# Packed transfers, fewer vector operations in the time mix, and one pair of expert banks in three passes of a macaron block

## What was changed

The host packs inputs by partition, so that each transfer moves one contiguous run for each partition, and the small inputs share transfers; the first batch of `x` is loaded in two halves, by two queues, and the output leaves in the packed form too. In the time mix the two differences `d1` and `d2` become one difference `q`, from which two ReLUs on ScalarE make the two exponents. The reciprocal is taken of the product of two denominators, and GpSimd forms the two cross products that it is multiplied with. The last sum of the channel mix moves from VectorE to GpSimd, with its factor 0.5 put into the value weights once. The passes (0, 3), (1, 0) and (1, 1) of the MoE use one pair of expert banks for all tiles, and the channel mix owns the other pair from the end of the pass (0, 2) to the start of the pass (1, 2). The ReLU values of the channel mix get four slots where there were two. The orders of all engines are rearranged (left out here).

```diff
-PAIRED = {(f, b) for f in range(2) for b in range(BATCHES)}
-BEFORE, AFTER = (0, 3), (1, 0)
+PAIRED = {(0, 0), (0, 1), (0, 2), (1, 2), (1, 3)}
+BEFORE, AFTER = (0, 2), (1, 2)
...
-            sp.dma_start(dst[:, 0], xin[:, 0]).then_inc(s_x[0], 16)
-            sp.dma_start(wgate[:, :], w_gate).then_inc(s_wg, 16)
-            sp.dma_start(bgate[:, :], b_gate).then_inc(s_wg, 16)
+            half = TOK // 2
+            sp.dma_start(X[:, 0:half], x[:, 0:half]).then_inc(s_x[0], 16)
+            sp.dma_start(cons[:, :], consts).then_inc(s_con, 16)
...
-                dve.scalar_tensor_tensor(d[:, o:o + TOK], PP[:, 0:TOK], decay[:, 0:1], PP[:, 1:TOK + 1],
-                                         ALU.add, ALU.subtract).then_inc(a["d1"], 1)
-
-            def att_d2(b):
-                dve.tensor_tensor(d[:, o:o + TOK], ps_hk[:, :], PP[:, 1:TOK + 1], ALU.subtract).then_inc(a["d2"], 1)
+                dve.scalar_tensor_tensor(slot(q, b), PP[:, 0:TOK], decay[:, 0:1], ps_hk[:, :],
+                                         ALU.add, ALU.subtract).then_inc(a["q"], 1)
...
+            def att_dd(b):
+                dve.wait_ge(a["new"], b + 1)
+                dve.tensor_tensor(dd[:, :], nd[:, TOK:TOK + TOK // 2], nd[:, TOK + TOK // 2:2 * TOK], ALU.mult).then_inc(a["dd"], 1)
+
             def att_recip(b):
-                dve.reciprocal(rden[:, :], nd[:, hi]).then_inc(a["recip"], 1)
+                dve.reciprocal(rdd[:, :], dd[:, :]).then_inc(a["recip"], 1)
...
-                dve.tensor_tensor(att[:, :], nd[:, lo], rden[:, :], ALU.mult).then_inc(a["att"], 1)
+                dve.tensor_tensor(grp(att[:, :], TOK // 2), grp(cross[:, :], TOK // 2),
+                                  rdd[:, :].unsqueeze(1).to_broadcast([C, 2, TOK // 2]), ALU.mult).then_inc(a["att"], 1)
...
-            def att_out(b):
-                dve.scalar_tensor_tensor(seq(X1, b), rkv[:, :], 0.5, xs[:, :], ALU.mult, ALU.add).then_inc(a["out"], 1)
...
+            def att_relu_q(b):
+                act.wait_ge(a["q"], b + 1)
+                act.activation(qq[b % 2][:, lo], slot(q, b), ACT.Relu, scale=-1.0)
+                act.activation(qq[b % 2][:, hi], slot(q, b), ACT.Relu).then_inc(a["relu_q"], 1)
...
-                act.activation(de[:, o:o + 2 * TOK], d[:, o:o + 2 * TOK], ACT.Exp).then_inc(a["exp_d"], 1)
+                act.activation(de[:, o:o + 2 * TOK], qq[b % 2][:, :], ACT.Exp, scale=-1.0).then_inc(a["exp_d"], 1)
...
+            def halve_wfv():
+                pool.wait_ge(s_wa, 16)
+                pool.tensor_tensor(wfv[:, :], wfv[:, :], halves[:, 0:1].to_broadcast([C, HC * C]), ALU.mult).then_inc(s_half, 1)
...
+            def att_cross(b):
+                pool.wait_ge(a["new"], b + 1)
+                for h in range(2):
+                    o, p = h * TOK // 2, TOK + (1 - h) * TOK // 2
+                    pool.tensor_tensor(cross[:, o:o + TOK // 2], nd[:, o:o + TOK // 2], nd[:, p:p + TOK // 2],
+                                       ALU.mult).then_inc(a["cross"], 1)
...
+            def att_out(b):
+                pool.wait_ge(a["xs"], b + 1)
+                pool.wait_ge(a["rkv"], b + 1)
+                pool.tensor_tensor(seq(X1, b), rkv[:, :], xs[:, :], ALU.add).then_inc(a["out"], 1)
```

More of the change, by code:

```diff
@@ L45, in macaron_kernel @@
         X1 = sb("X1", C, BATCHES * TOK)
[L47 to L51, removed]
+        cons = sb("cons", C, E + NV + C)
+        bias = sb("bias", 1, E * C + E)
+        ln0_b = sb("ln0_b", C, 2 * C)
+        watt = sb("watt", C, (5 + 2 * HC) * C)
+        wgate, vec, ident = cons[:, 0:E], cons[:, E:E + NV], cons[:, E + NV:E + NV + C]
+        bexp, bgate = bias[:, 0:E * C], bias[:, E * C:E * C + E]
+        w0b, b0b = ln0_b[:, 0:C], ln0_b[:, C:2 * C]
+        wfk, wfv = watt[:, 5 * C:(5 + HC) * C], watt[:, (5 + HC) * C:(5 + 2 * HC) * C]
         ones = sb("ones", C, NV)
@@ L100, in macaron_kernel @@
         PP = sb("PP", C, TOK + 1)
-        d = sb("d", C, 2 * 2 * TOK)
+        q = sb("q", C, 2 * TOK)
+        qq = [sb(f"qq_{s}", C, 2 * TOK) for s in range(2)]
         de = sb("de", C, 2 * 2 * TOK)
@@ L109, in macaron_kernel @@
         nd = sb("nd", C, 2 * TOK)
-        rden = sb("rden", C, TOK)
+        dd = sb("dd", C, TOK // 2)
+        rdd = sb("rdd", C, TOK // 2)
+        cross = sb("cross", C, TOK)
         att = sb("att", C, TOK)
@@ L362, in _ @@
             for _ in range(WARM_UP):
-                pe.matmul(ps_o[:, :], decay_w[:, 0:C], decay_w[:, :], start=True, stop=True)
-            pe.wait_ge(s_id, 16)
+                pe.matmul(ps_o[:, :], zeros[:, 0:C], zeros[:, :], start=True, stop=True)
+            pe.wait_ge(s_con, 16)
             fold_gate()
@@ L377, in _ @@
             moe_transpose(0, 1, 3)
+            moe_lo(0, 0, 1)
+            moe_logits(0, 1)
             moe_hi(0, 0, 0)
             moe_hi(0, 0, 1)
[L380 to L387, removed]
             moe_transpose(0, 2, 0)
             moe_transpose(0, 2, 1)
-            moe_hi(0, 1, 2)
             moe_transpose(0, 2, 2)
             moe_transpose(0, 2, 3)
+            moe_hi(0, 0, 2)
+            moe_lo(0, 0, 2)
+            moe_hi(0, 0, 3)
+            moe_lo(0, 0, 3)
+            moe_hi(0, 1, 0)
             moe_lo(0, 1, 0)
             moe_logits(0, 2)
+            moe_hi(0, 1, 1)
             moe_lo(0, 1, 1)
+            moe_hi(0, 1, 2)
+            moe_lo(0, 1, 2)
             moe_transpose(0, 3, 0)
@@ L415, in _ @@
             att_k(0)
-            att_v(0)
-            moe_lo(0, 3, 0)
             moe_hi(0, 2, 3)
             moe_hi(0, 3, 0)
+            moe_lo(0, 3, 0)
+            att_v(0)
+            moe_hi(0, 3, 1)
             moe_lo(0, 3, 1)
-            moe_hi(0, 3, 1)
-            moe_lo(0, 3, 2)
             moe_hi(0, 3, 2)
+            att_r(0)
             att_hT(1, 0)
             att_hT(1, 1)
+            att_hT(1, 2)
+            att_hT(1, 3)
+            att_k(1)
             moe_hi(0, 3, 3)
-            att_hT(1, 2)
+            moe_lo(0, 3, 2)
+            att_o(0)
+            att_v(1)
             moe_lo(0, 3, 3)
[L429 to L432, removed]
             att_h2T(0, 0)
@@ L454, in _ @@
             att_v(2)
-            att_hT(3, 0)
             att_h2T(1, 0)
             att_h2T(1, 1)
+            att_h2T(1, 2)
+            att_hT(3, 0)
+            att_h2T(1, 3)
             att_hT(3, 1)
             att_hT(3, 2)
-            att_h2T(1, 2)
             att_hT(3, 3)
-            att_h2T(1, 3)
             att_r(2)
             att_k(3)
+            moe_transpose(1, 0, 0)
+            moe_transpose(1, 0, 1)
+            moe_transpose(1, 0, 2)
+            moe_transpose(1, 0, 3)
             att_kf(1, 0)
@@ L467, in _ @@
             att_kf(1, 1)
+            moe_logits(1, 0)
+            att_kv(1, 0)
             att_kf(1, 2)
@@ L597, in moe_stats @@
                     dve.wait_ge(a["out"], b + 1)
+                elif t == 2 and f == 0 and b == 0:
+                    dve.wait_ge(s_xb, 16)
                 stats_of(f"m{f}", SRC[f], b, t, moe[f]["stats"])
@@ L993, in _ @@
+            att_sumA(0)
+            att_stats(2, 3)
+            moe_combine(0, 3, 0, 3)
             att_aggr(2)
             att_veps(2)
-            att_sumA(0)
+            att_sumB(0)
             att_shift2(1)
-            moe_combine(0, 3, 2, 1)
+            moe_combine(0, 3, 1, 0)
             att_e2v(0)
             att_old(0)
+            moe_combine(0, 3, 1, 1)
+            att_new(0)
             att_shift(2)
-            att_new(0)
+            att_dd(0)
+            moe_combine(0, 3, 1, 2)
@@ L1016, in _ @@
             att_stats3(0, 3)
-            att_stats2(2, 3)
+            moe_combine(0, 3, 2, 0)
             att_aggr3(0)
             att_veps3(0)
+            moe_combine(0, 3, 2, 1)
+            att_stats2(2, 0)
+            moe_combine(0, 3, 2, 2)
+            att_ev(1)
+            att_shift3(0)
+            moe_combine(0, 3, 2, 3)
+            att_stats2(2, 1)
+            att_e2v(1)
+            att_stats2(2, 2)
+            att_sumA(1)
+            moe_combine(0, 3, 3, 0)
+            att_stats2(2, 3)
+            moe_combine(0, 3, 3, 1)
             att_aggr2(2)
+            moe_combine(0, 3, 3, 2)
+            att_veps2(2)
+            att_xk2(0)
             att_stats(3, 0)
-            moe_combine(0, 3, 3, 2)
+            moe_combine(0, 3, 3, 3)
+            att_sumB(1)
+            att_shift2(2)
             att_stats(3, 1)
-            att_veps2(2)
-            moe_combine(0, 3, 3, 3)
-            att_shift3(0)
-            att_max(1)
             att_stats(3, 2)
+            att_old(1)
             att_stats(3, 3)
-            att_d2(1)
+            att_new(1)
+            att_dd(1)
             att_aggr(3)
-            att_d1(1)
             att_veps(3)
-            att_z(1)
-            att_shift2(2)
-            att_xk2(0)
-            att_ev(1)
-            att_sumB(1)
-            att_sumA(1)
-            att_e2v(1)
-            att_old(1)
+            att_recip(1)
             att_shift(3)
```

(274 more changed lines are left out.)

535 lines of the change are left out of this document (231 added, 304 removed).

## The computation

```python
x = x + 0.5 * moe(layernorm(x))          # 8 experts, the best 2 by softmax gate, renormalised
x = x + rwkv(layernorm(x))
x = x + 0.5 * moe(layernorm(x))

def rwkv(x):
    x = ln(x, ln0);  h = ln(x, ln1);  xx = time_shift(h)
    k, v, r = (mix(h, xx, tm) @ W.T for tm, W in ((tmk, Wk), (tmv, Wv), (tmr, Wr)))
    att = wkv(-exp(time_decay), time_first, k, v)      # a scan over the tokens, kept stable by a running maximum:
    #   p = max(pp, u + k);    y = (exp(pp-p)*aa + exp(u+k-p)*v) / (exp(pp-p)*bb + exp(u+k-p))
    #   p2 = max(pp + w, k);   aa, bb = exp(pp+w-p2)*aa + exp(k-p2)*v, exp(pp+w-p2)*bb + exp(k-p2);   pp = p2
    x = x + (sigmoid(r) * att) @ Wo.T
    h2 = ln(x, ln2);  xk2, xr2 = mix(h2, time_shift(h2))
    return x + sigmoid(xr2 @ Wfr.T) * (square(relu(xk2 @ Wfk.T)) @ Wfv.T)    # the channel mix, 512 hidden
```

## Where the time went without the edit

| what | before |
|---|---|
| median of 3 runs | 177.64 us (176.87 to 179.04) |
| profiled execution, its own time | 177.82 us |
| its span | 175.8 us, mean granted TensorE clock 0.961 |
| TensorE (PE) busy | 152.2 us, 87% |
| VectorE (DVE) busy | 150.4 us, 86% |
| ScalarE (ACT) busy | 117.3 us, 67% |
| GpSimd (POOL) busy | 93.4 us, 53% |
| share of the chain that ended last | PE 53%, DVE 27%, ACT 9%, issue 5%, POOL 4% |

### Profiler output for the unedited kernel

How to read it: one execution, slowest core, us unless ns; L and a number is a source line. 1 busy time by engine, 2 the same in 40 slices (tenths; PEclk the granted TensorE clock), 3 DMA queues, 4 the chain that set the end, 5 groups by cost and what they waited for, 6 DMA issues and landing times.

```text
span 175.8 us, 2451 instructions
## 1 busy us (share of the span) xinstructions
PE 152.2 (87%) x582; PEld 83.3 (47%) x582; DVE 150.4 (86%) x560; ACT 117.3 (67%) x295; POOL 93.4 (53%) x154
## 2 busy tenths in 40 slices
PE   6999999989861980989975989899979999999990
PEld 2536545534321330454743455747857764545430
DVE  1659899999999999899999999999777468887982
ACT  3345898764893932889558668966686757986670
POOL 1223899996996698404640005200341605998994
PEclk9999999999999696599997899999999999999999
DMA  4850000000000000000000000000000000011021
GB/s 146 250 204 2 0 0 6 0 4 0 0 0 0 0 0 0 0 2 4 0 0 2 0 0 0 0 4 0 2 0 4 0 0 0 2 60 52 10 75 47
DMA packets 5730, 3.83 MB, mean 22 GB/s; under 512 B 595, under 2 KB 5075, under 8 KB 5716
## 3 DMA queue, kind: packets, MB, share of 16 engines
q1 hardware_dynamic: 5282, 3.09, 5.9%
q10 hardware_dynamic: 434, 0.59, 1.0%
HBM read 2.64 MB, written 1.05 MB: 21 GB/s over the span
## 4 chain that ended last, share of the span: by engine, by line
PE 53%; DVE 27%; ACT 9%; issue 5%; POOL 4%; POOLq 0%; ACTq 0%; DVEq 0%
PE bank L283 10%; PE bank L264 9%; DVE acc L674 7%; PE bank L348 5%; PE bank L296 4%; PE bank L363 4%; PE bank L297 3%; PE bank L357 3%; DVE stats_a L561 3%; PE bank L245 2%; DVE rden L793 2%; PE bank L329 2%; ACT de L1300 2%; DVE mv_a L567 2%; PE bank L236 2%
## 5 line engine op out<-in xcount | busy, mean ns | idle before, releaser
L1275 ACT ACTIVATE prod<-bank,gate 128x128 f32<-128x128 f32 x128 | 36.1, 376 | 8.7 <-PE bank L283 7.7
L283 PE MATMUL bank<-wexpf,xnT 128*128 128x512 f32 x64 | 33.5, 614 | 1.8 <-ACT prod L1275 1.8
L674 DVE SCALAR_TENSOR_TENSOR acc<-bank,gate,acc 128x128 f32<-128x128 f32 x96 | 33.1, 345 | 1.6
L264 PE MATMUL bank<-wexpf,xnT 128*128 128x512 f32 x64 | 33.8, 613 | 0.7 <-DVE acc L674 0.7
L1592 POOL TENSOR_TENSOR pair<-prod 128x256 f32<-128x256 f32 x32 | 23.1, 726 | 16.4 <-ACT prod L1275 16.0
L1571 POOL TENSOR_TENSOR rstd_a<-veps_a,mhalf 128x4 f32<-128x4 f32 x12 | 13.0, 1085 | 22.8 <-DVE veps_a L729 16.3
L1571 POOL TENSOR_TENSOR rstd_m<-veps_m,mhalf 128x4 f32<-128x4 f32 x8 | 8.2, 1030 | 27.9 <-DVE veps_m L606 27.6
L348 PE MATMUL bank<-xk,wfk 128*128 128x512 f32 x32 | 17.0, 613 | 1.3 <-ACT rl L1344 1.3
L283 PEld LDWEIGHTS bank<-wexpf,xnT 128*128 128x128 f32 x64 | 11.3, 193 | 12.6 <-issue 8.4
L1249 ACT ACTIVATE xn<-X,shift_m,rstd_m 128x128 f32<-128x128 f32 x32 | 14.1, 489 | 4.0 <-DVE shift_m L574 4.0
L264 PEld LDWEIGHTS bank<-wexpf,xnT 128*128 128x128 f32 x64 | 11.3, 195 | 11.7 <-issue 8.2
(11 more groups left out here) (118 smaller groups left out, 307.8 us busy)
## 6 DMA issues: line engine op xcount, KB each, us to landing
X<-in_x_in SPq DMA_DIRECT2D x4, 256.0 KB, 5.0
y_out<-X SPq DMA_DIRECT2D x3, 256.0 KB, 2.3
wexp<-in_w_exp ACTq DMA_DIRECT2D x2, 256.0 KB, 3.8
watt<-in_w_att SPq DMA_DIRECT2D x1, 320.0 KB, 5.8
wfk<-in_w_ffn_k SPq DMA_DIRECT2D x1, 256.0 KB, 6.2
wfv<-in_w_ffn_v SPq DMA_DIRECT2D x1, 256.0 KB, 7.0
y_out<-X SPq DMA_DIRECT2D x4, 64.0 KB, 1.6
ident<-in_ident ACTq DMA_DIRECT2D x1, 64.0 KB, 2.7
```

Of the source, the lines that this page charges most:

```text
L264: pe.matmul(expert_banks(f, b, t)[0][:, :], slot(xnT, b, t * C, C), wexpf[:, 0:HALF * C], start=True, stop=True).then_inc(m["lo"], 1)
L283: pe.matmul(expert_banks(f, b, t)[1][:, :], slot(xnT, b, t * C, C), wexpf[:, HALF * C:E * C], start=True, stop=True).then_inc(m["hi"], 1)
L674: dve.scalar_tensor_tensor(mine, expert_banks(f, b, t)[0][:, e * C:(e + 1) * C], gates_of(gate, b)[:, t * E + e:t * E + e + 1], mine if e ...
L1275: i = act.activation(prod[:, o:o + C], expert_banks(f, b, t)[1][:, e * C:(e + 1) * C], ACT.Copy, scale=gates_of(gate, b)[:, t * E + HALF + ...
```

## A guess before measuring

It took VectorE to set the pace from 20 to 120 us and TensorE to be full after about 130 us. Terms: 177.6 - 8 - 2 - 1 + 1 = 167.6; predicted 167.5 us, range 161 to 174.5.

## Timing with the edit

Faster: a run takes 4.1% less time than it did.

| what | before | after |
|---|---|---|
| median | 177.25 us (4 runs) | 170.34 us (4 runs, 169.8 to 170.54) |
| ratio after / before | | 0.9587, 95% interval 0.9514 to 0.966 |
| profiled execution, its own time | 177.82 us | 170.18 us |
| its span | 175.8 us | 168.4 us |
| mean granted TensorE clock in it | 0.961 | 0.950 |

The kernel is 4.1% faster (1 - 0.9587), which is 6.9 us of the medians against the 10.1 us that were forecast. The span fell by 7.4 us: TensorE is idle 6.4 us less and busy 1.0 us less.

A forecast was written before the change was run, and what follows sets the result against it.

The forecast's parts named there:

- two smaller gains: Besides the first-stage gain: 2 us from TensorE standing less at low clock, 1 us from the transfers at the start.
- VectorE time in the first stage: From 20 to 120 us, where VectorE sets the pace: 10.8 us leave it over four batches, 8 shorten the stage.
- Two us from TensorE standing less at low clock: With smaller gaps in its work, TensorE stands less at low granted clock (0.85, 0.84 in two early stretches): 2 us gained.
- One us from the transfers: At the start: transfers feed it 1 us sooner at best, since warm-up matmuls hold TensorE until 8 us.
- The bank split as what fills TensorE's middle: The single bank pair lets the second MoE begin before the channel mix ends, filling TensorE's middle; no size of its own.
- One us for GpSimd and ScalarE: GpSimd takes two products and a sum per batch, ScalarE two ReLUs; both have slack in the middle: 1 us charged.
- The strongest rival, one bank pair exposing 10 us of matmuls: Three one-pair passes: twelve tiles each expose 0.86 us; with 3 us GpSimd lateness about 181 us; slower by over 2%: 0.05.

## Review

### Why the prediction was right, and which of its terms were not

The predicted 167.5 us (its terms add up to 167.6) missed the measured 170.34 us by 2.8 us, inside its range of 161 to 174.5 us. The main cause of the gain was named: before, VectorE was busy 97.1 of the 100 us from 20 to 120 us and fed TensorE late, and the change takes 10.2 us off VectorE (150.4 to 140.2 us). With the old arithmetic (two differences, the full reciprocal, the last sum on VectorE) put back in the new kernel the time was 178.83 us, so the whole gain of 6.9 us hangs on it. Of two smaller gains that the sum counted, 3 us together, little or nothing shows.

- **VectorE time in the first stage: right in cause, and about right in size.** The prediction let 8 of 10.8 us count and charged 1 us for the engines that get the work. The old arithmetic put back cost 8.2 to 8.5 us, with that charge and any effect of the clock in it. With the full reciprocal alone put back it was 174.25 us. Four useless reciprocals of 1.74 us each on VectorE cost 5.2 to 5.6 us in the time mix and 1.0 to 1.4 us in the second MoE (1.8 to 2.0 us at a like TensorE clock): VectorE's time is dear where it is full and cheap where TensorE is. At the early price, 0.74 to 0.8 us for each, the 10.2 us come to 7.6 to 8.2 us, an estimate by another way that agrees.
- **Two us from TensorE standing less at low clock: this step failed.** The mean granted clock went from 0.961 to 0.950 in the profiled executions, and TensorE's busy time fell only by 1.0 us. The holes in TensorE's work became smaller, but there are still holes: it was busy 7.17 us from 60 to 70 us and 7.21 us from 80 to 90 us, and the clock was 0.83 and 0.84 there, a mix of 1.2 and 2.4 GHz. A hole and a low clock do not always fall together: with the old arithmetic put back TensorE was busy only 5.52 us from 60 to 70 us, at 1.00. And the clock was worth little here: the run of the new kernel at 0.989 was only 0.4 to 0.7 us faster than those at 0.95.
- **One us from the transfers: this step failed.** The prediction called it the best case and counted it in full. The statistics of batch 0 start at 4.32 us, as before (4.31), though the packets fell from 5730 to 2465. TensorE's first expert matmul starts 0.45 us sooner, by an earlier end of its warm-up, and the first combine 1.1 us later (17.94 for 16.88 us), by VectorE's new order.
- **The bank split as what fills TensorE's middle: half right.** The split lets three passes of the experts do with one pair of PSUM banks, so that the second MoE can begin before the channel mix ends. It fills nothing by itself. With the split, the transfers and the new order, but the old arithmetic, the second MoE's first expert matmul started at 110.99 us (117.81 before), and yet the time was 0.5% above the kernel before (interval 0.02 to 0.93%), and TensorE was idle 14.2 us between 40 and 110 us, against 15.2 before and 8.9 with the whole change.
- **One us for GpSimd and ScalarE: not measured by itself, and far too little in the old order.** The prediction took their slack in the middle as given, though GpSimd was already busy 9.16 us from 60 to 70 us. In the old order, with the old banks, the new arithmetic made the kernel slower, 186.32 us where it stood in the old places and 180.87 us with a few places mended. In the first of the two VectorE waited 4.8 us for ScalarE's exponents and 4.7 us for GpSimd's new sum; in the second it still waited 3.1 us for those exponents (0.3 before), and GpSimd was full (10.00 of 10 us) from 60 to 70 us. Perfetto Trace Analysis in the Trainium skill (section Optimizing Scalar/DVE Operations) warns that moving work between VectorE and GpSimd might not help, as they share a port to SBUF. Both kinds of outcome are in these runs, a gain in the one order and a loss in the other, and the losing runs show waits for results above all.
- **The strongest rival, one bank pair exposing 10 us of matmuls: it shows, but smaller and elsewhere.** VectorE's waits for a refilled bank grew from 3.2 to 8.8 us, but 7.6 us of them lie between 126 and 144 us, where the channel mix gave TensorE other matmuls: it was busy 39.3 of the 40 us from 110 to 150 us. The prediction expected VectorE's attention work to cover them; it was TensorE's own work. TensorE's waits for a bank to be combined grew from 0.7 to 4.5 us, and 3.8 us of them lie in the last pass of the first MoE, where VectorE was full. The whole of split, order and transfers came out at 0.9 us of loss without the arithmetic.

So the measured sum has two terms: 8.2 to 8.5 us from the arithmetic, all of its effects together, and 0.9 us back for the rest. They make up the gain by how they were measured, so this is no further check. What stays open is how much the bank split and how much the new order does to make the arithmetic pay, as the new order can't run with the old banks (a pass of the second MoE would wait for a channel mix that stands behind it); a new order made for the old banks was not tried, nor one for the old arithmetic with the split.

### What to carry to other kernels

Price an engine's time by stage before you shorten its work: a useless operation of known length, put into each stage in turn, tells what a microsecond there is worth (here about 0.8 us early and 0.2 to 0.3 us late). Work that leaves a full engine must land where the receiver's queue is free at that moment, and not only on average; otherwise the order has to be made anew with it. A looser buffer dependency may gain nothing until the engines that feed the work have time, as here.

### What the runs showed of the hardware

VectorE and GpSimd held each other up. In the kernel after, a GpSimd power of 128x4 that takes 1.02 us when alone took 1.85 us beside a VectorE scan, on VectorE and then on GpSimd (start, us):

```profile
49.80 1.22 DVE L764 TENSOR_TENSOR_SCAN AB<-de 128x512 f32<-128x512 f32 x1
```

```profile
49.97 1.85 POOL L1585 TENSOR_TENSOR rstd_a<-veps_a,mhalf 128x4 f32<-128x4 f32 x1 [0.19 <-DVE veps_a L694]
```

The power ends 0.8 us after the scan does (51.82 against 51.02 us), as if it had begun only late in the scan. In the kernel before it was the other way round: the same scan started at 49.67 us, while a pair sum ran on GpSimd from 49.61 to 50.34 us, and took 1.74 instead of 1.22 us:

```profile
49.61 0.73 POOL L1592 TENSOR_TENSOR pair<-prod 128x256 f32<-128x256 f32 x1
```

```profile
49.67 1.74 DVE L765 TENSOR_TENSOR_SCAN AB<-de 128x512 f32<-128x512 f32 x1
```

SBUF — State Buffer in the Trainium skill (section SBUF: two separate sides) says that a VectorE operation with two inputs in SBUF and a GpSimd operation take a shared pair of ports in turn, each for the whole instruction; both cases fit that, with a delay of 0.8 and of 0.5 us.

A reciprocal's time went with its length, 3.35 us for 512 and 1.74 us for 256 elements, where a product of 256 took 0.43 us; that is what made one product and half a reciprocal cheaper than a whole one. And runs of one kernel differed in their mean granted TensorE clock, 0.95 in three runs of the kernel after (170.18 to 170.54 us) and 0.989 in the fourth, which was only 0.4 to 0.7 us faster.
